# Cross attention of layer 3: the four turns of its loop written out, with constants in place of registers

**Trace summary.** One profiled execution on the slowest core, in us unless ns is written; L12 is line 12 of the kernel. 1 busy time (PEld: TensorE's weight loads), 2 busy tenths in 40 slices (PEclk: granted clock), 3 DMA queues, 4 the chain that ended last, 5 costly groups with the idle time before them and its releaser, 6 DMA issues. The chain is left out here.

```text
span 2353.7 us, 40749 instructions
## 1 busy us (share of the span) xinstructions
PE 1939.4 (82%) x12992; PEld 1320.9 (56%) x12996; DVE 1512.3 (64%) x4034; ACT 1024.9 (44%) x2637; POOL 938.0 (40%) x1405
## 2 busy tenths in 40 slices
PE   5998569999578943999999886766997899999955
PEld 2554347888466522665675554554565565656544
DVE  5674757777488987666667657767774464554650
ACT  2564345555343322447447455322343545454621
POOL 3451245666341300554445442113564243342534
PEclk7899669999889965999999997988999999999967
DMA  1000610111220000000000000000000000000042
GB/s 40 2 1 1 283 57 15 22 19 21 42 125 1 1 1 0 1 1 0 0 0 1 1 1 1 1 0 1 1 2 6 1 1 0 0 0 0 0 138 75
DMA packets 34639, 50.81 MB, mean 22 GB/s; under 512 B 3289, under 2 KB 29017, under 8 KB 33856
## 3 DMA queue, kind: packets, MB, share of 16 engines
q1 hardware_dynamic: 26352, 40.73, 5.0%
q0 software_dynamic: 8144, 8.27, 2.0%
HBM read 39.00 MB, written 10.06 MB: 21 GB/s over the span
## 5 line engine op out<-in xcount | busy, mean ns | idle before, releaser
L3282 ACT ACTIVATE l3x_lane_p<-l3x_lane_s,l3x_lane_nmax 128x192 f32<-128x192 f32 (+1 forms) x256 | 118.9, 472 | 111.7 <-DVE l3x_lane_nmax L3340 111.7
L3129 POOL TENSOR_TENSOR l3x_lane_pc<-l3x_lane_p,l3x_lane_rec 128x128 f32<-128x128 f32 x128 | 51.1, 399 | 245.9 <-DVE l3x_lane_rec L3347 244.6
L337 POOL TENSOR_TENSOR l2a_lane_p<-l2a_lane_p,l2a_lane_weight 128x512 f32<-128x512 f32 (+1 forms) x128 | 105.8, 826 | 108.3 <-DVE l2a_lane_weight L673 105.2
L573 ACT ACTIVATE l2a_lane_p<-l2a_lane_r,l2a_lane_nmax 128x128 f32<-128x128 f32 (+1 forms) x256 | 105.8, 429 | 43.4 <-DVE l2a_lane_nmax L661 43.4
L1153 DVE TENSOR_REDUCE l0a_nmax<-l0a_first 128x2 f32<-128x512 f32 x128 | 82.4, 687 | 39.8 <-PE l0a_first L943 37.8
L435 PE MATMUL l2a_lane_r<-l2a_lane_kbd,l2a_lane_q 128*128 128x256 f32 (+1 forms) x256 | 107.6, 506 | 0.0
L3130 POOL TENSOR_TENSOR l3x_lane_p<-l3x_lane_p,l3x_lane_rec 128x512 f32<-128x512 f32 (+1 forms) x128 | 105.7, 826 | 0.0
L3340 DVE TENSOR_REDUCE l3x_lane_nmax<-l3x_lane_s 128x2 f32<-128x640 f32 (+1 forms) x128 | 87.8, 687 | 24.0 <-PE l3x_lane_s L3193 23.4
L3189 PE MATMUL l3x_lane_s<-l3x_lane_k,l3x_lane_q 64*128 64x320 f32 (+1 forms) x512 | 89.9, 428 | 10.3 <-ACT l3x_lane_p L3282 8.5
L943 PE MATMUL l0a_first<-l0a_km,l0a_q 32*128 32x512 f32 x256 | 94.2, 739 | 0.8 <-DVE l0a_nmax L1153 0.8
L393 PE MATMUL l2a_lane_r<-l2a_lane_xnT,L_attn_weights 128*128 128x256 f32 x384 | 91.9, 395 | 0.0
(11 more groups left out here) (805 smaller groups left out, 5734.1 us busy)
## 6 DMA issues: line engine op xcount, KB each, us to landing
L_ffn_weights<-L_ffn SPq DMA_DIRECT2D x1, 13435.0 KB, 36.0
l3f_w<-L_ffn_W SPq DMA_DIRECT2D x16, 256.0 KB, 6.0
L_attn_weights<-L_attn SPq DMA_DIRECT2D x1, 2449.0 KB, 12.0
L_xattn_weights<-L_xattn SPq DMA_DIRECT2D x1, 2114.0 KB, 18.2
L_ffn_weights<-L_ffn SPq DMA_DIRECT2D x16, 128.0 KB, 3.7
l0f_rows<-l0f_act SPq DMA_DIRECT2D x1, 1056.0 KB, 5.5
l0f_rowv<-L_ffn SPq DMA_DIRECT2D x1, 1024.0 KB, 4.6
l0f_acc<-sb_x SPq DMA_DIRECT2D x1, 1024.0 KB, 5.4
```

The source lines that it names most:

```text
L337: pool.tensor_tensor(P[:, :, 0:n], P[:, :, 0:n], by[:, i % self.PR, :].unsqueeze(2).to_broadcast([128, 2, n]), ALU.mult).then_inc(self.p_d ...
L573: e = act.activation(self.P[m][:, hh, 0:n], R.bank(k)[:, hh * S:hh * S + n], ACT.Exp, bias=self.nmax[:, m, hh:hh + 1], accum_out=self.sums ...
L3282: e = act.activation(self.P[m][:, hh, :, :].rearrange("p t k -> p (t k)")[:, 0:n], self.scores[:, hh * 512:hh * 512 + n], ACT.Exp, bias=se ...
```

**Timings so far.**

- median of 3 runs: 2357.04 us (2350.61 to 2359.57)
- profiled execution: 2355.59 us, span 2353.7 us
- instructions in the profile: 40749
- TensorE matmul busy: 1939.4 us, 82%
- VectorE, ScalarE, GpSimd busy: 64%, 44%, 40%
- DMA instruction queues: 1.29 MB in 79 packets, 0.52 MB in 64 packets

**Computes.**

```python
xn  = layer_norm(layer_norm(x[b])) * g1 + b1        # 256 x 128
cn  = layer_norm(ctx[b]) * g2 + b2                  # 64 x 128
q   = xn @ Wq
k,v = split(concat(cn, xn) @ Wkv)                   # 64 + 256 keys
s   = q @ k.T / 8 + mask                            # context mask, and causal on the 256
x[b] += softmax(s) @ v @ Wo + bo
```

**Change tried.** On each of four engines the hardware loop becomes a Python loop, so that the four turns stand in the program one behind the other. The same generators give the same instructions in the same order; `i` is a number in place of a register, and with it every wait value and address that is worked out from it.

```diff
-            with pool.Fori(0, B // LANES) as i:
+            for i in range(B // LANES):
                 in_turn(*(ln.pool(pool, i) for ln in lanes))
...
-            with pe.Fori(0, B // LANES) as i:
+            for i in range(B // LANES):
                 in_turn(*(ln.tensor(pe, i) for ln in lanes))
...
-            with act.Fori(0, B // LANES) as i:
+            for i in range(B // LANES):
                 in_turn(*(ln.scalar(act, i) for ln in lanes))
...
-            with v.Fori(0, B // LANES) as i:
+            for i in range(B // LANES):
                 in_turn(*(ln.vector(v, i) for ln in lanes))
```

**Estimate beforehand.** The prediction took the changed stage as bound by TensorE, busy 100.97 of 106 us in the second turn. From 2357 us it took 4 us for the fence and 2 for waits: 2351 us, 8 times in 10 between 2334 and 2361.

**Outcome.** Change in run time: -0.38%.

| | before | after |
|---|---|---|
| median of 11 runs | 2354.76 us | 2346.68 us (2338.28 to 2352.11) |
| ratio, 95% interval | | 0.9962 (0.9946 to 0.9978) |
| profiled execution | 2355.59 us, span 2353.7 us | 2338.29 us, span 2336.5 us |

The account below looks back on a forecast made before the run.

Parts of the forecast that it names:

- register address of the fence matmul: TensorE's mask matmul in the item loop: a constant address saves an estimated 0.03 us per item, 4 us over 128 items.
- additions ahead of waits: Register additions before waits, on engines that mostly wait for something else: removing them saves 2 us more.
- the branch: End of each turn of the changed stage: already free, so three boundaries at zero give zero.
- the added code: Each turn's instructions fetched once instead of the same turn four times: charged nothing, as the first turn already runs new code.
- The comparison that the prediction made: Item loop: fence begins 0.52 us after scores, register-free products 0.55 us after theirs; most of the gap read as matmul shape change.
- The strongest way to a gain: Fence matmul in the item loop: register address costs some 0.2 us of the 0.52, 128 times 26 us, giving 2331 us.

Follow-up runs that it names:

- the kernel with 211.87 us in it: Only TensorE's loop written out, the other three engines' loops kept, against the whole kernel before: 2353.81 us, ratio 1.000 (0.9982 to 1.0017).

**Why the prediction was right in its sum and wrong in its terms.**

The prediction was 2351 us, 6 us under 2357: 4 us for the register address of the fence matmul, 2 us for the additions ahead of waits, nothing for the branch and nothing for the added code. Measured were 2346.68 us, 8.1 us under the 2354.76 of the runs beside it, ratio 0.9962 (0.9946 to 0.9978), inside the range of 2334 to 2361.

**The main cause.** About 2 us are saved inside the loop, by ScalarE. The larger part, about 6 us, comes only when the feed forward part runs behind the changed stage, though the change does not touch its code. With that part left out, eleven stages took 2260.49 us with the loop and 2258.81 without; the whole kernel gained 8.1 us (5 to 13 by the interval), and 9.1 us with all loops but TensorE's written out (2343.58 us against 2352.63 of the kernel before beside it, ratio 0.9964, 0.9947 to 0.9981). The five runs each without that part spread over 9.5 and 7.8 us, so the 6 us are a rough size.

In the traces the feed forward part took 82.13 us before and 80.54 with TensorE's loop alone written out, and 77.48 and 77.66 in the two kernels that are faster, at a granted clock of 0.72 and 0.74 against 0.77. TensorE's clock has two levels here, 1.2 and 2.4 GHz. From about the part's start, the two slower kernels have 41.0 and 37.5 us at the lower level without a break; in the two faster ones the higher level comes back after 10.2 us, for 3.4 us, and 20.5 us at the lower level follow. Windows of these stretches, before:

```profile
2259.04:2300.00 40.96, 21.60 (x102) 18.43 (x103) 16.18 (x73) 7.78 (x18) 11.52 (x14) 0.50 0.68 198
```

and after:

```profile
2244.95:2255.10 10.15, 4.24 (x20) 3.89 (x21) 8.16 (x46) 4.92 (x11) 3.76 (x6) 0.50 0.62 176
2255.20:2258.55 3.35, 3.23 (x29) 3.13 (x28) 0.34 (x3) 0.00 (x0) 0.00 (x0) 1.00 0.95 283
2258.60:2279.00 20.40, 5.67 (x40) 4.57 (x41) 8.89 (x33) 1.74 (x4) 6.60 (x7) 0.50 0.89 262
```

The part's 32 router matmuls, which choose the rows' experts, fall into the long stretch before, and after mostly into the 3.4 us. Before:

```profile
2266.99 6.84 PE L3611 MATMUL l3f_lps<-L_ffn_weights,l3f_xnT 128*128 128x8 f32 x32
```

After:

```profile
2254.43 3.99 PE L3611 MATMUL l3f_lps<-L_ffn_weights,l3f_xnT 128*128 128x8 f32 x32
```

With TensorE's loop alone written out they took 6.83 us, with the other three 3.94 us.

Ahead of them TensorE made the same 16 transposes in all four kernels, after an idle time of 8.92 and 8.93 us in the two slower kernels and 9.31 and 9.32 us in the two faster ones. That idle time does not decide it: with the last two stages alone it was 9.33 us with the loop and 8.82 without, and the routers ran at the higher level in both (4.04 and 3.79 us). There the part still took 82.12 and 80.69 us at the same clock of 0.73, and the gain behind the changed stage is 2.5 us (4.93 of the two stages less 2.38 of the one), so fast routers are not enough, and the clock does not explain that gain. Nor is it added code: the part fetches 0.06 MB of instructions in all four kernels. That the larger part comes only with the feed forward part is shown by leaving it out, within the noise of five runs; that the clock is the means is read from one trace of each kernel and not shown; what makes the clock differ is open.

**The 2 us for register additions ahead of waits: right in size, by luck.** A turn went from 105.59 to 105.06 us, 2.1 us in four. The prediction took the 2 us as a small sum over all engines, and no row gave the size. It was one addition on one engine: in 7 steps of a turn ScalarE's wait for the row maximum stood on a register addition, so that the exponential of the softmax was issued only after the addition, 0.94 us after the start of the maximum in place of 0.85 to 0.87. TensorE's next scores wait for that exponential: in one such step their weight loads had 0.29 us of idle time ahead of them before and 0.21 after. Seven times about 0.08 us is 0.56, near the 0.53 us of a turn. With ScalarE's loop alone written out a turn took 105.07 us, with TensorE's alone 105.61.

**The 4 us for the fence's register address: wrong.** This is the step that failed. The prediction charged 0.03 us for the register address of each of 128 fence matmuls, which add the mask to the scores. The fence begins 0.53 us after the scores with a constant address, 0.52 with a register. The 0.52 us run from start to start, and the four score matmuls themselves last 0.59 us, so the gap was no idle time. The comparison that the prediction made, with 0.55 us at the products of weights and values, where no register stands, left nothing for the register; the 0.03 us was not read from any row. The strongest way to a gain, 26 us if the address cost 0.2 us of the same gap, falls with it.

**The branch at the end of a turn, put at nothing: right.** On TensorE, from the first output matmul to the next turn's transposes it is 7.25 us with and without it.

**The added code, put at nothing: right for the turns.** 0.34 MB more instructions are fetched, and in the second turn TensorE is busy for 100.86 of 105.5 us, against 100.97 of 106 before; all turns after take 105.05 or 105.06 us. The reason was partly wrong: the prediction had the loop's code fetched again in each turn, but the changed stage fetched 0.14 MB with the loop and 0.47 MB written out.

**What the prediction left out** is the stage behind. It looked for the price of every instruction that goes away, and took the clock of the other stages as given. The sum came out near by luck, because a term of 4 us that does not exist stood in for 6 us that were not thought of.

**What to carry to other kernels.**

In this kernel the register additions on TensorE were free: without them a turn took 105.61 us against 105.59. Those on ScalarE that carried the wait that ends last, between the maximum and the exponential, were paid at about 0.08 us in each of 28 steps. Look at the order of instructions for a wait that sits on an addition, on the engines in the chain and not only on the busiest one. When a small change moves the time by more than its own stage shows, split both traces by stage with the granted clock, and measure with the next stage left out, before giving the change the credit. A trace is one execution: compare its time with the median first.

**What the runs showed of the hardware.**

The branch at the end of a turn of some 640 matmuls cost no time that a trace shows on TensorE (7.25 us at the boundary with and without it). A register addition that held ScalarE's wait put off the exponential behind it by about 0.08 us (0.94 against 0.85 to 0.87 us from the start of the maximum). The time of code that nobody touched moved by more than the change: the first stage took 220.12, 211.87, 211.16 and 209.61 us in four traces of the whole kernel at granted clocks of 0.89 to 0.95; the kernel with 211.87 us in it gained nothing over the one with 220.12 by the medians (ratio 1.000, 0.9982 to 1.0017). The changed stage's first 32 projections took 9.70 us or 8.54 us with the same instructions, at a granted clock of 0.73 and 0.83.
